# Expert layer in tiles of 128 with their own experts, parts of nine and seven groups, the last graph layer started ahead of it

### What does this kernel compute?

```python
x = x + gnn(layernorm(x), adj, ...)          # two graph convolutions
x = x + ffn6(layernorm(x), ...)              # 6 experts of 128-128-128, 2 of them per row
x = x + gnn2(layernorm(x), adj, ...)         # 7 factors of x times one 896x128 matrix
x = x + ffn8(layernorm(x), ...)              # 8 experts, 2 per row:

logits = xt @ Wr + br
top_p, top_idx = top_k(softmax(logits), 2); weights = top_p / top_p.sum()
xe = layernorm(xt) * ln_g[e] + ln_b[e]
h = gelu(xe @ W1[e] + b1[e])                 # 128 -> 512, float32
y = h @ W2[e] + b2[e]                        # 512 -> 128
out = (weights * y[chosen]).sum()
```

### What does the change do?

The eight-expert layer keeps steps of 256 rows, but each half of 128 has its own expert, its own W1 copy, and its own hidden matmuls, GELUs and bias adds; experts are rounded up to 128 rows. Part 0 has groups 0 to 8 (at most 79 tiles of 128, 40 steps), part 1 groups 9 to 15 (63 tiles, 32 steps): 72 steps. Two steps C, with no expert work in them, stand between Z and D; group 15's second graph layer starts there, and its pieces are also placed at half steps, between the hidden matmuls and the rest of a D step. Part 1's ranks come at D step 4 in place of step 9; part 0's come one step after group 8's logits (Z step 32 in place of 29). W1 copies are made two steps ahead in place of three. Groups 0 to 4 are finished during D, 5 to 15 after it.

```diff
-    PD = [(0, 8), (8, 16)]
+    PD = [(0, 9), (9, 16)]
-    NBD = [((g1 - g0) * N * 2 + ED * (BLK - 1)) // BLK for g0, g1 in PD]
+    NBD = [-(-(((g1 - g0) * N * 2 + ED * (P - 1)) // P) // BT) for g0, g1 in PD]
     PLAN += [("Z", 0, i) for i in range(NZ + 2)]
+    PLAN += [("C", 0, i) for i in range(2)]
     PLAN += [("D", 0, i) for i in range(ND + 1)]
-    OFF_LAST = dict(stats=0, nb=1, apply=1, t1=2, scaled=2, graph=3, resid=4, statsd=4, nbd=5, applyd=5,
-                    t2=6, logit=6, lg=7)
+    OFF_LAST = dict(stats=0, nb=1, apply=1, t1=1.5, scaled=1.5, graph=2, resid=2.5, statsd=2.5, nbd=3, applyd=3.5, t2=4, logit=4.5, lg=5)
-    FIRST[15] = AT[("D", 0, 1)]
+    FIRST[15] = AT[("C", 0, 0)]
-    FINAL = {AT[("D", 0, D0[1] + 18 + 2 * n)]: g for n, g in enumerate(range(*PD[0]))}
-    LAST = list(range(*PD[1]))
+    EARLY = 5
+    FINAL = {AT[("D", 0, D0[1] + 15 + 3 * n)]: PD[0][0] + n for n in range(EARLY)}
+    LAST = list(range(EARLY, G))
-        LX, LZ, LW = 6, 6, 5
+        LX, LZ, LW, WB = 6, 4, 6, H
...
             def d_hidden(j):
+                at_d[j] = [pe.value_load(blkD_e[0:1, BT * j + t:BT * j + t + 1], min_val=0, max_val=ED - 1) for t in range(BT)]
                 pe.wait_ge(e_xT, j + 1)
-                pe.wait_ge(e_w1, j + 1)
-                for c in range(HC):
-                    if j >= 1 and c % 2 == 0:
-                        pe.wait_ge(e_h, HC * (j - 1) + c + 2)
-                    z = bank[1 + c // 2]
-                    ins = mm(z[:, (c % 2) * BLK:(c % 2 + 1) * BLK], W1s[:, j % LW, c * P:(c + 1) * P], xTD[:, j % 4, :],
-                             start=True, stop=True)
-                    if c % 2:
-                        ins.then_inc(e_hp, 1)
+                pe.wait_ge(e_w1, BT * (j + 1))
+                for t in range(BT):
+                    if j >= 1:
+                        pe.wait_ge(e_h, HC * (BT * (j - 1) + t + 1))
+                    for c in range(HC):
+                        ins = mm(bank[1 + t][:, c * P:(c + 1) * P], W1s[:, (BT * j + t) % LW, c * P:(c + 1) * P],
+                                 xTD[:, j % 4, t * P:(t + 1) * P], start=True, stop=True)
+                    ins.then_inc(e_hp, 1)
...
             def gelus(j):
-                for c in range(HC):
-                    if c % 2 == 0:
-                        act.wait_ge(e_hp, 2 * j + c // 2 + 1)
-                    act.activation(hT[:, j % 2, c, :], bank[1 + c // 2][:, (c % 2) * BLK:(c % 2 + 1) * BLK],
-                                   ACT.Gelu, bias=W1s[:, j % LW, H + c:H + c + 1]).then_inc(e_h, 1)
+                for t in range(BT):
+                    act.wait_ge(e_hp, BT * j + t + 1)
+                    for c in range(HC):
+                        act.activation(hT[:, j % 2, c, t * P:(t + 1) * P], bank[1 + t][:, c * P:(c + 1) * P],
+                                       ACT.Gelu, bias=W1s[:, (BT * j + t) % LW, WB + c:WB + c + 1]).then_inc(e_h, 1)
...
                 if kind == "D":                      # PE; DVE and ACT have the same half step
                     if i < ND:
                         d_hidden(i)
+                    between(k - 0.5)
                     if i + 3 < ND:
                         d_turn(i + 3)
                     if 0 <= i - 1:
                         d_outer(i - 1)
...
             def route_d(p):
-                places(ohD, ED, nt, slotD[:, :, g0 * NT:g1 * NT], D0[p])
+                places(ohD, ED, nt, slotD[:, :, g0 * NT:g1 * NT], BT * D0[p], P)
...
-                blocks(ED, NBD[p], blkD[:, D0[p]:D0[p + 1]], blkD_e[0:1, D0[p]:D0[p + 1]], P)
+                blocks(ED, BT * NBD[p], blkD[:, BT * D0[p]:BT * D0[p + 1]], blkD_e[0:1, BT * D0[p]:BT * D0[p + 1]], P)
...
                     if 0 <= i - 2:
                         d_result(i - 2)
+                    between(k - 0.5)
+                    if i + 2 < ND:
+                        d_weights(i + 2)
                     if i + 3 < ND:
-                        d_weights(i + 3)
                         d_inputs(i + 3)
```

More of the change, by code:

```diff
@@ L278, in program @@
         cnti = sb("cnti", [P, 2, 8], I32)
-        NBM = max(max(NBB), max(NBD))
+        NBM = max(max(NBB), BT * max(NBD))
         iotab = sb("iotab", [P, NBM])
@@ L282, in program @@
         blkB = sb("blkB", [1, NBM])
-        blkD = sb("blkD", [P, D0[-1]])
+        blkD = sb("blkD", [P, BT * D0[-1]])
         blkB_e = sb("blkB_e", [1, B0[-1]], I32)
-        blkD_e = sb("blkD_e", [1, D0[-1]], I32)
+        blkD_e = sb("blkD_e", [1, BT * D0[-1]], I32)
         slotf = sb("slotf", [P, 2, MT])
@@ L359, in ftile, with frows, sums_of @@
             return FB[:, ((4 * k + g // QB) % 3) * QT + (g % QB) * NT + c, :]
-        def fquarter(g):
+        def frows(g, h):
+            a, b = (g % QB) * NT, (g % QB + h - g) * NT
             if g >= 3 * QB:
-                return FQ
+                return FQ[:, a:b, :]
             t = ((4 + g // QB) % 3) * QT
-            return FB[:, t:t + QT, :]
+            return FB[:, t + a:t + b, :]
+        def sums_of(w):
+            return bank[7][:, w:2 * w] if 2 * w <= 512 else bank[6][:, 0:w]
         def logits_bank(g):
@@ L655, in _ @@
                     some_of(back, 1)
[L656 to L661, removed]
+                for h in (k - 0.5, k):
+                    for g in units("stats", h):
+                        if on_pool(2, g):
+                            power_c(g)
+                    for g in units("statsd", h):
+                        if on_pool(3, g):
+                            power_d(g)
                 for c, o in ((0, 0), (1, 1), (2, 2), (3, 3)):
@@ L700, in ranks @@
                 mm(bank[7][:, 0:w], tri[:, :], seen[:, 0:w], start=True, stop=True)
-                mm(bank[7][:, w:2 * w], ones[:, :], seen[:, 0:w], start=True, stop=True,
+                if 2 * w > 512:
+                    pe.wait_ge(d_lg, logits_done[0])
+                    pe.wait_ge(c_fT, turned1[0])
+                    pe.wait_ge(d_fT, turned2[0])
+                mm(sums_of(w), ones[:, :], seen[:, 0:w], start=True, stop=True,
                    skip_group_check=True).then_inc(ranks_p, 1)
@@ L923, in turn1 @@
                     pe.wait_ge(d_fT, turned2[0])
+                pe.wait_ge(ranks_used, ranked[0])
                 turned1[0] += 1
@@ L980, in d_turn @@
                 ins.then_inc(e_tp, 1)
+            at_d = {}
             def d_hidden(j):
+                at_d[j] = [pe.value_load(blkD_e[0:1, BT * j + t:BT * j + t + 1], min_val=0, max_val=ED - 1) for t in range(BT)]
                 pe.wait_ge(e_xT, j + 1)
-                pe.wait_ge(e_w1, j + 1)
-                for c in range(HC):
-                    if j >= 1 and c % 2 == 0:
-                        pe.wait_ge(e_h, HC * (j - 1) + c + 2)
-                    z = bank[1 + c // 2]
-                    ins = mm(z[:, (c % 2) * BLK:(c % 2 + 1) * BLK], W1s[:, j % LW, c * P:(c + 1) * P], xTD[:, j % 4, :],
-                             start=True, stop=True)
-                    if c % 2:
-                        ins.then_inc(e_hp, 1)
+                pe.wait_ge(e_w1, BT * (j + 1))
[6 more added lines that the diff above has]
+                    ins.then_inc(e_hp, 1)
             def d_outer(j):
-                e = pe.value_load(blkD_e[0:1, j:j + 1], min_val=0, max_val=ED - 1)
-                pe.wait_ge(e_h, HC * (j + 1))
                 if j >= 2:
@@ L999, in d_outer, with between @@
                 for t in range(BT):
+                    pe.wait_ge(e_h, HC * (BT * j + t + 1))
                     for k in range(HC):
                         ins = mm(outer[j % 2][:, t * D:(t + 1) * D], hT[:, j % 2, k, t * P:(t + 1) * P],
-                                 W2b[:, bass.ds(e, 1), k * D:(k + 1) * D].rearrange("p a n -> p (a n)"),
+                                 W2b[:, bass.ds(at_d[j][t], 1), k * D:(k + 1) * D].rearrange("p a n -> p (a n)"),
                                  start=(k == 0), stop=(k == HC - 1))
                 ins.then_inc(e_yp, 1)
+            def between(k):
+                for g in units("t1", k):
+                    turn1(g)
+                for g in units("graph", k):
+                    graph(g)
+                for g in units("t2", k):
+                    turn2(g)
+                for g in units("logit", k):
+                    logits(g)
             for k, (kind, p, i) in enumerate(PLAN):
@@ L1075, in _ @@
                     weights_bias(g)
[L1076 to L1083, removed]
+                between(k)
                 if k in RANKS_B:
@@ L1297, in weigh, with between @@
                 ins.then_inc(z_w, 1)
+            def between(k):
+                for g in units("lg", k):
+                    logits_copy(g)
+                for g in units("stats", k):
+                    if not on_pool(2, g):
+                        root_c(g)
+                for g in units("statsd", k):
+                    if not on_pool(3, g):
+                        root_d(g)
+                for g in units("apply", k):
```

(85 more changed lines are left out.)

### What did one profiled run look like?

One profiled execution on the slowest core, in us unless ns is written; L12 is line 12 of the kernel. 1 busy time (PEld: TensorE's weight loads), 2 busy tenths in 40 slices (PEclk: granted clock), 3 DMA queues, 4 the chain that ended last, 5 costly groups with the idle time before them and its releaser, 6 DMA issues.

```text
span 938.4 us, 16044 instructions
## 1 busy us (share of the span) xinstructions
PE 854.6 (91%) x4920; PEld 656.9 (70%) x4920; DVE 535.8 (57%) x1839; ACT 433.6 (46%) x990; POOL 440.6 (47%) x498
## 2 busy tenths in 40 slices
PE   8999999989898788999988999996999999999950
PEld 3555555545576676777766777886999999999950
DVE  4854491814635556888678767648444444467616
ACT  3306135162576555664643756442544444444424
POOL 3212047773000743630004777242777777777770
PEclk9999899999999899999999999998999999999995
DMA  8999001220234536100000111311333233356318
GB/s 252 252 213 295 9 1 51 64 71 29 62 92 135 145 87 236 46 24 1 1 1 29 51 54 52 86 49 32 87 95 86 89 90 87 118 187 178 109 54 268
DMA packets 112821, 90.77 MB, mean 97 GB/s; under 512 B 11274, under 2 KB 103440, under 8 KB 112484
## 3 DMA queue, kind: packets, MB, share of 16 engines
q1 hardware_dynamic: 99556, 62.58, 25.4%
q0 software_dynamic: 13184, 27.16, 8.8%
HBM read 41.18 MB, written 48.53 MB: 96 GB/s over the span
## 4 chain that ended last, share of the span: by engine, by line
PE 80%; DVE 11%; ACT 3%; issue 3%; POOL 1%; DMA 1%; DVEq 1%; POOLq 0%; SPq 0%; ACTq 0%
PE bank L1001 14%; PE bank L989 13%; PE bank L941 7%; PE bank L787 6%; PE bank L720 5%; PE bank L880 4%; PE bank L895 4%; PE bank L887 4%; PE bank L801 2%; PE bank L979 2%; PE bank L737 2%; PE bank L852 2%; PE bank L806 2%; PE bank L868 2%; PE bank L729 1%
## 5 line engine op out<-in xcount | busy, mean ns | idle before, releaser
L1285 ACT ACTIVATE mid<-bank,mid 128x256 f32<-128x256 f32 x312 | 130.5, 471 | 169.7 <-PE bank L989 168.0
L1001 PE MATMUL bank<-early,mid 128*128 x1248 | 153.8, 277 | 4.8 <-DVE FB L1737 4.8
L1001 PEld LDWEIGHTS bank<-early,mid 128*128 128x128 f32 x1248 | 147.3, 194 | 5.2 <-issue 5.0
L614 POOL DMA_INDIRECT xd_slots<-FB,slotD x96 | 94.6, 986 | 116.9 <-DVEq L1698 88.0
L989 PE MATMUL bank<-mid 128*128 128x256 f32 x624 | 148.4, 381 | 0.2 <-DVE mid L1715 0.2
L604 POOL DMA_INDIRECT ygx<-yb_slots,slotB x64 | 61.4, 960 | 130.3 <-DMA yb_slots<-early 79.4
L989 PEld LDWEIGHTS bank<-mid 128*128 128x128 f32 x624 | 113.1, 191 | 12.8 <-issue 0.4
L627 POOL DMA_INDIRECT zd_rows<-FB,idx x88 | 85.1, 967 | 44.0 <-issue 22.2
L589 POOL DMA_INDIRECT xb_slots<-FB,slotB x64 | 62.9, 983 | 20.2 <-issue 19.1
L1719 DVE TENSOR_SCALAR mid<-bank,lngb_sb 128x256 f32<-128x256 f32 x78 | 42.3, 543 | 51.6 <-PE bank L979 51.5
L1607 DVE SCALAR_TENSOR_TENSOR xs<-bank,cB,xs 128x128 f32<-128x128 f32 x192 | 53.7, 342 | 25.1 <-PE bank L895 24.0
(11 more groups left out here) (223 smaller groups left out, 1466.0 us busy)
## 6 DMA issues: line engine op xcount, KB each, us to landing
xd_slots<-FB SPq DMA_DIRECT2D x12, 845.0 KB, 14.5
mid<-xd_slots SPq DMA_DIRECT2D x78, 130.0 KB, 2.3
xb_slots<-zeros SPq DMA_DIRECT2D x2, 2688.0 KB, 18.8
early<-xb_slots SPq DMA_DIRECT2D x42, 128.0 KB, 2.4
yb_slots<-early SPq DMA_DIRECT2D x42, 128.0 KB, 1.8
out<-xs SPq DMA_DIRECT2D x16, 256.0 KB
early<-zd_rows SPq DMA_DIRECT2D x8, 512.0 KB, 5.7
early<-in_W2p SPq DMA_DIRECT2D x1, 2560.0 KB
```

The lines of the kernel that those rows point to most:

```text
L614: pool.indirect_dma_start(XD[:, :], bass.IndirectOffsetOnAxis(ap=slotD[:, j, t:t + 1], axis=0), ftile(1, t // NT, t % NT), None).then_inc( ...
L1001: ins = mm(outer[j % 2][:, t * D:(t + 1) * D], hT[:, j % 2, k, t * P:(t + 1) * P], W2b[:, bass.ds(e, 1), k * D:(k + 1) * D].rearrange("p a ...
L1285: act.activation(hT[:, j % 2, c, :], bank[1 + c // 2][:, (c % 2) * BLK:(c % 2 + 1) * BLK], ACT.Gelu, bias=W1s[:, j % LW, H + c:H + c + 1]) ...
```

### What were the times without the change?

| | |
|---|---|
| time, median of 3 runs | 943.61 us (939.34 to 944.6) |
| the profiled execution | 940.14 us, span 938.4 us |
| PE busy | 854.6 us (91%) |
| DVE / ACT / POOL busy | 535.8 / 433.6 / 440.6 us |
| granted TensorE clock | 0.969 mean |
| chain that ended last | PE 80%, DVE 11%, ACT 3%, issue 3%; PE L1001 14%, L989 13% |
| longest wait of PE in D | 4.8 us at L1001, ended by DVE L1737 |
| last 13.4 us (925.00 to 938.40) | PE 0.00, DVE 9.58, ACT 5.39 us busy, DMA share 0.81 |

### What did the forecast say?

TensorE, with hardly a gap in the eight-expert stage, was taken as the bound. Terms -18 + 22 + 2 + 3 - 2 = +7, less 2 us of swallowed gaps: +5, from 943.6 to about 949 us, range 940 to 958.

### What happened to the run time?

The kernel now needs 0.84% more time.

The changed kernel took 951.81 us (median of 6 runs, 948.15 to 953.43) against 942.84 us for the kernel before, measured with it: ratio 1.0084, 95% interval 1.0056 to 1.0112. It is slower by 0.8%. The profiled execution took 950.91 us with a span of 949.1 us, 10.7 us over the span before.

What follows compares the result with a forecast made beforehand.

Steps and rivals of the forecast that it cites:

- A step costs 3.80 us in place of 3.74, and six fewer save 18 us: Eight-expert stage D on TensorE: 72 steps of 3.80 us in place of 78 of 3.74, 18 us less.
- The first block is loaded 26 us later: Start of D: 72 transfers (10 us more) begin three Z steps later (14 us), rank chains 2 us; load slides 26 us.
- TensorE waits 22 us: Between Z and D: first load slides 26 us, about 4 us are slack, so TensorE stands still about 22 us.
- the slack: Start of D: the first block was loaded 4.6 us before TensorE turned it, so 4 us or so of delay are absorbed.
- Restart at a lower clock, 2 us: Start of D: after standing still, TensorE may restart at a lower clock, costing 2 us.
- The rank chain in the stage costs 3 us more: In D: VectorE's rank chain already stopped TensorE 4.8 us; weights copied two steps ahead, twice the copies: 3 us more.
- ScalarE and VectorE get more, smaller instructions, but were under half busy, so they cost nothing: In D: both engines get more, smaller instructions but were under half busy there; no cost entered in the sum.
- A shorter tail and group 15's chain give 2 us: End of kernel: group 15's shorter chain and a tail with seven groups in place of eight give back 2 us.

### Why was the prediction right?

The forecast was 949 us, slower by 0.6%, because a longer and later scatter ahead of the eight-expert stage costs more than six steps save. The measured time was 951.8 us, slower by 0.8%. The main cause is what was forecast. With nine groups in the first part, its routing is computed three steps later and has 72 indirect transfers in place of 64; the last one started at 614.05 us in place of 583.89, and TensorE stood still for 16.5 us. With eight and eight groups, nothing else edited, the kernel took 938.1 us in place of 951.8 (0.9969 of the time of the kernel before in place of 1.0084), and that wait was gone. In the profiles the late routing cost 24.0 us, 16.7 between the stages and 7.3 in the stage ahead, and the eight-expert stage and the tail gave 16.7 back. The 7.3 us were not foreseen, and that the sum came out so near is in part luck.

Point by point:

- *A step costs 3.80 us in place of 3.74, and six fewer save 18 us.* The price was exact (1.79 + 0.22 + 1.79), and six fewer steps are worth 18.1 us at these prices. TensorE's weight loads are busy 80.00 of 80 us in the steady stretch from 720 to 800 us, 74.59 before. By the Trainium skill, "TensorE: Matmul & The Clock Gate", section "Back-to-back issue gap", the spacing in a stream of weight loads and matmuls is set by both together; the trace agrees, in that sixteen instructions of 128 columns, with a weight load each, take 1.79 us where eight of 256 took 1.73, and the loads now fill the step.
- *The first block is loaded 26 us later.* 29.7 us (616.39 against 586.73), of which 3.4 lie ahead of all changed code; counted from the start of the stage ahead it is 26.3. The scatter began 16.7 us later by that count, where 16 were forecast, and the eight transfers more made 10 us, at 1.29 us from one start to the next. GpSimd ran them back to back (mostly 0.96 us each and 0.30 us between), and the runs moved the wait both ways: 7.7 us with 64 transfers started as late, none with 64 started early. The Trainium skill, "DMA: Bandwidth & Descriptors", section "SWDGE vs HWDGE vs iDMA", says that for transfers issued from GpSimd that engine computes the descriptors itself; the trace agrees in that each takes 0.96 us of its time.
- *TensorE waits 22 us.* 16.5 us. This term was too large because the stage ahead, which computes all six experts of groups 8 to 15, ended later by itself, and that was not in the sum: it took 241.4 us in place of 234.1. The other way went the slack, 2.3 us where some 4 were assumed: the block was loaded 4.6 us before its use, but the load takes 2.3 us to land (616.39 to 618.69). 26.3 - 7.3 - 2.3 = 16.7, what was measured between the stages. The rank chain on VectorE now falls three steps later, where it holds up a residual add (4.9 us) and the next graph layer (1.5 us); in the kernel before it held up the graph layer for 2.2 us. The rank matmul itself waits 4.3 us in place of 3.7, and the clock of the stage is 0.96 in place of 0.99. With eight and eight groups and the ranks merely delayed as much, the stage took 241.6 us; with them early, 234.2. The wait and this stage together are 24 us, close to the 22 forecast, but one of the two terms was never foreseen.
- *Restart at a lower clock, 2 us.* The granted clock was 0.70 of full in the first 20 us of the new stage, with TensorE busy 16 us of them: an estimate of 0.30 x 16 = 5 us.
- *The rank chain in the stage costs 3 us more.* It did not: TensorE waited 2.3 + 4.1 us around it in place of 2.5 + 4.8. Time was lost in the first steps instead. In the first 80 us the kernel did about 13.2 steps (223.3 / 3.80 = 58.8 of 72 left), before 15.5. So the stage got 10.6 us shorter, not the 15 that the sum had (18 less 3).
- *ScalarE and VectorE get more, smaller instructions, but were under half busy, so they cost nothing.* VectorE was not under half: it was busy 160.3 of the stage's 313.9 us (51%), and 49.7 of its first 80 (62%). In a kernel with eight and eight groups and group 15 in its old place, VectorE's work done once for both halves made the stage 5.2 us shorter. This term was missing from the sum.
- *A shorter tail and group 15's chain give 2 us.* The tail alone gave 6.1 us. GpSimd starts its last transfer 2.9 us after TensorE's end in place of 7.7, and seven groups remain where there were eight. VectorE, which stood still for 13.5 us of the tail before, now finishes four earlier groups while the last results are scattered and read back, and then goes on without a gap. Group 15's new place is worth some 3 to 7 us besides: with it put back the kernel took 955.2 us.

The errors largely cancelled. Unforeseen were 7.3 us in the stage ahead and 4.4 in the eight-expert stage; the time between the stages was 5.3 us shorter than the 22 forecast, and the tail gave 4.1 us more. That leaves 2.3 us over the forecast of +5; the remaining 3.4 us of the profiled difference of 10.7 lie ahead of all code that was changed.

Why even without the wait the tiles of 128 gain so little is partly shown. With parts of eight and eight groups and the last group in its old place, the kernel took 942.2 us, ratio 1.0009 (0.9989 to 1.0028), though it has the six steps less: the first 80 us of the eight-expert stage hold 11.7 steps in place of 15.5, with TensorE standing still 15.5 us in place of 10.0 and a clock of 0.89 in place of 0.96. With VectorE's copies, scalings and bias adds done once for both halves it took 933.8 us, ratio 0.9914 (0.9885 to 0.9943). So the doubled small instructions on VectorE give back 5 to 9 us of the saving (8.5 by the medians; in the profiles 5.2 in the stage and 3.5 in the tail); what gives back the rest at the start of the stage stays open. A second part of the answer is GpSimd: in that kernel it starts the last result transfer 9.4 us after TensorE's end, and VectorE stands still for 7.7 us until the results are read back. With eight and eight groups and group 15's new place it is 6.8 us.

### What carries over to other kernels?

Before moving a boundary between two parts, find what must be complete before the next stage's first load, and lay its start, its count and its price for each on the timeline: here 64 transfers of 1.29 us let the first load go 5 us ahead of its use, and the new boundary moved that load by 30 us. Price the place of a long dependent chain too, since the same chain three steps later held up other work by 7 us. A step that is bound by one engine in the steady state tells what a removed step saves there; at the start of the stage, where other engines are behind, doubled small instructions can take a part of that back (5 to 9 us of 18 here).

### What did the runs show of the hardware?

After 16.5 us without a matmul TensorE was granted 0.70 of its full clock over the next 20 us, and the sixteen-instruction hidden part took 3.75 us in place of 1.79, which is its lower level (1.2 against 2.4 GHz). The first 20 us of that stage:

```profile
618.70:638.70 20.00, 15.97 (x93) 14.46 (x94) 11.17 (x38) 5.86 (x16) 0.00 (x0) 0.70 0.23 55
```

Much shorter stalls had it too: in the kernel with eight and eight groups, where the longest wait at the start of the stage was 5.1 us, the first 20 us had a clock of 0.57, with TensorE busy 11.3 of them. Stalls in the middle of dense work can thus cost more than their own length. In the changed kernel 11 us of waits between 506 and 528 us went with a clock of 0.86 from 480 to 540 us. The length of the waits alone does not give the clock, though: with eight and eight groups this stretch had 0.91 both with the early ranks (TensorE busy 53.3 of 60 us) and with the late ones (48.8 of 60).
